# Local attention: the turn of the probabilities of two tiles back, moved in front of the scores of a tile

## What was changed

In each step TensorE first turns the own-window probabilities of tile t-2 and then makes the scores of tile t with slot 0 and, at steps 0 and 1, the projections. Before, the turn stood behind these and in front of slot 1. The other engines' programs are the same.

```diff
                 for t in range(TB + 3):
                     u, v = t - 2, t - 3
-                    if t < TB:
-                        score(t)
-                        renewed_here = stage == "descend" and t == HB
-                        if not renewed_here:
-                            slot(t, 0)
-                    if t < 2:
-                        for n in fills(t):
-                            project(n)
                     if 0 <= u < TB:
                         i = b * TB + u
                         if u == 0:
                             pe.wait_ge(qkv_evac, NG * (b + 1))
                         for g in range(2):
                             pe.wait_ge(probs_made, 2 * i + g + 1)
...
                             for q in range(4):
                                 ins = pe.transpose(ps[4 + g][:, P * q:P * (q + 1)], E[:, u % 3, 4 * g + q, OWN[q % 2]], ident[:])
                             ins.then_inc(p_turned, 1)
+                    if t < TB:
+                        score(t)
+                        renewed_here = stage == "descend" and t == HB
+                        if not renewed_here:
+                            slot(t, 0)
+                    if t < 2:
+                        for n in fills(t):
+                            project(n)
                     if t < TB:
                         slot(t, 0 if renewed_here else 1)
```

## The computation

```python
def local_attn(x, Wqkv, Wout):          # b = 4, n = 1024, W = 64, H = 8, DH = 64
    q, k, v = jnp.split(x @ Wqkv.T, 3, axis=-1)
    q, k, v = map(towin, (q, k, v))
    ke, ve = (expand(k), expand(v))     # window before, own, window behind
    sim = jnp.einsum('bhnid,bhnjd->bhnij', q, ke) * SCALE
    sim = jnp.where(valid[None, None, :, None, :], sim, -1000000000.0)
    attn = jax.nn.softmax(sim, axis=-1)
    o = jnp.einsum('bhnij,bhnjd->bhnid', attn, ve)
    return o.transpose(0, 2, 3, 1, 4).reshape(b, n, H * DH) @ Wout.T

def route(x, routing_token, num_tokens):    # iterated beside the tiles of local attention
    def body(ab, _):
        a, bb = ab
        a = EPS * (logk - jax.nn.logsumexp((s + bb) / EPS, axis=-1, keepdims=True))
        bb = -jax.nn.relu(s + a)
        return ((a, bb), None)
    (a, bb), _ = jax.lax.scan(body, ..., length=NITERS)
    return jax.lax.top_k(jnp.exp((s + a + bb) / EPS), num_tokens)
```

## The kernel as it stood

| what | value |
|---|---|
| median of 3 runs | 943.16 us (934.75 to 944.9) |
| the profiled execution's own time | 945.87 us |
| its span | 944.0 us |
| TensorE matmul busy | 837.7 us (89%) |
| TensorE weight load busy | 726.8 us (77%) |
| VectorE busy | 515.0 us (55%) |
| ScalarE busy | 530.9 us (56%) |
| GpSimd busy | 255.5 us (27%) |
| mean granted TensorE clock | 0.96 of full speed |

### Its profile

The page is one execution under the profiler, slowest core; times in us unless marked ns, Lnnn a source line. Parts: engine busy times, 40 slices in busy tenths (PEclk is TensorE's granted clock), DMA queues, the critical chain, the costliest instruction groups (busy, mean ns, idle before and its releaser), DMA issues. The chain is left out here.

```text
span 944.0 us, 20296 instructions
## 1 busy us (share of the span) xinstructions
PE 837.7 (89%) x7222; PEld 726.8 (77%) x7222; DVE 515.0 (55%) x1453; ACT 530.9 (56%) x2093; POOL 255.5 (27%) x207
## 2 busy tenths in 40 slices
PE   4889998998999996498999989999899898969996
PEld 3679987997998896277787777887788677856774
DVE  2557667676766565643345334453775635543553
ACT  2677757857785883446564447555564256623332
POOL 3023312322331332302441123401342015652000
PEclk9999999999999999599999989999999889989998
DMA  9501100010000001100011000100011003220000
GB/s 267 186 21 35 35 24 17 28 44 2 34 34 23 23 29 40 51 2 1 18 36 41 1 1 29 41 23 1 7 36 52 1 1 129 69 65 10 6 6 12
DMA packets 31685, 34.93 MB, mean 37 GB/s; under 512 B 4144, under 2 KB 29808, under 8 KB 31600
## 3 DMA queue, kind: packets, MB, share of 16 engines
q1 hardware_dynamic: 29920, 30.80, 10.0%
q0 software_dynamic: 960, 2.62, 0.9%
q10 hardware_dynamic: 720, 0.39, 0.2%
HBM read 16.50 MB, written 13.11 MB: 31 GB/s over the span
## 5 line engine op out<-in xcount | busy, mean ns | idle before, releaser
L276 ACT ACTIVATE cross_probs<-psum,cross_mx 128x77 f32<-128x77 f32 x512 | 159.3, 362 | 57.3 <-DVE cross_mx L355 57.2
L711 POOL TENSOR_TENSOR window_E<-window_E,window_wrc 128x768 f32<-128x768 f32 x64 | 92.6, 1466 | 270.3 <-DVE window_wrc L1081 263.6
L202 POOL TENSOR_TENSOR cross_probs<-cross_probs,cross_rc 128x1232 f32<-128x1232 f32 x32 | 72.3, 2261 | 230.9 <-DVE cross_rc L396 230.9
L276 ACT ACTIVATION_READ_ACCUMULATOR cross_probs<-psum,cross_mx 128x1 f32 x512 | 124.6, 243 | 0.0
L779 ACT ACTIVATE window_E<-psum,window_wmx 128x192 f32<-128x192 f32 x256 | 104.0, 442 | 32.4 <-DVE window_wmx L1027 32.4
L510 PE MATMUL psum<-cross_Uhi,cross_pThi 128*128 128x256 f32 x320 | 93.1, 291 | 7.7 <-DVE cross_pTlo L363 7.7
L510 PE MATMUL psum<-cross_Uhi,cross_pTlo 128*128 128x256 f32 x320 | 90.5, 283 | 0.0
L510 PE MATMUL psum<-cross_Ulo,cross_pThi 128*128 128x256 f32 x320 | 90.5, 283 | 0.0
L1173 PE MATMUL psum<-window_ysplit,window_Whi 128*128 128x512 f32 x256 | 80.4, 421 | 4.9 <-DVE window_ysplit L852 2.6
L510 PEld LDWEIGHTS psum<-cross_Uhi,cross_pThi 128*128 128x128 f32 x320 | 60.9, 190 | 9.5 <-issue 6.7
L1027 DVE TENSOR_REDUCE window_wmx<-psum 128x4 f32<-128x768 f32 x64 | 58.2, 951 | 16.3 <-PE psum L1211 15.2
(11 more groups left out here) (247 smaller groups left out, 1998.7 us busy)
## 6 DMA issues: line engine op xcount, KB each, us to landing
all_XR<-x SPq DMA_DIRECT2D x4, 1024.0 KB, 13.0
x_rows<-cross_x1b SPq DMA_DIRECT2D x32, 128.0 KB, 1.7
all_XR<-cross_x1b SPq DMA_DIRECT2D x32, 128.0 KB, 2.0
z_rows<-all_XR SPq DMA_DIRECT2D x32, 128.0 KB, 1.7
out<-window_outb SPq DMA_DIRECT2D x32, 128.0 KB, 1.7
window_Wst<-WqkvT SPq DMA_DIRECT2D x1, 1536.0 KB, 6.2
cross_WqT<-xWqT SPq DMA_DIRECT2D x1, 1024.0 KB, 18.0
cross_Wo<-xWo SPq DMA_DIRECT2D x1, 1024.0 KB, 11.8
```

Of the source, the lines that this page charges most:

```text
L202: pool.tensor_tensor(pr, pr, cols(rc[:, t % 2], M), ALU.mult).then_inc(probs_made, 1)
L276: ins = act.activation(probs[:, t % 4, at], banks_s[j][:, M * hd - c0:M * (hd + 1) - c0], ACT.Exp, bias=mx[:, t % 2, hd:hd + 1], accum_out ...
L711: pool.tensor_tensor(e, e, cols(rc[:, t % 2, 4 * g:4 * g + 4], 3 * W), ALU.mult).then_inc(probs_made, 1)
```

## Measured

The kernel now needs 1.5% more time.

The changed kernel takes 954.7 us (median of 4 runs, 952.15 to 957.07); the kernel before, with one more run beside it, 939.27 us. The ratio is 1.015, with a 95% interval of 1.011 to 1.019, so the change costs 14 us (0.015 x 939.27; 10 to 18 us by the interval). The profile after has a span of 954.6 us, and TensorE is busy for 841.1 us against 837.7. One profiled run against another differs by 10.6 us, less than the medians do: in the profiled run of before the clock was down in a part that the change does not touch (0.88 of full speed from 720 to 778 us; 1.00 in the same part after, from 736 to 790 us).

A forecast was written before the change was run, and what follows sets the result against it. TensorE was taken to bound the kernel where the change acts, without idle time in the steady steps. Added costs of 3.1 + 3.6 + 1.1 = 7.8 us gave 951 us, range 943 to 961.

The forecast's parts named there:

- No gain from ScalarE's earlier copies: Steady steps: ScalarE gets the turned probabilities earlier, but TensorE hardly waits for ScalarE there, so nothing was credited.
- A round trip in each "descend" step from two updates side by side: Steps 3, 5, 6 and 7 of two rows: slot 1 directly behind slot 0 exposes VectorE's sum, 8 x 0.39 = 3.1 us.
- A longer wait at step 2: Step 2 of four rows: VectorE's neighbours' copy comes 0.90 us later, TensorE arrives as before, 4 x 0.90 = 3.6 us.
- The small terms: Step 4 of two rows, 0.2 us each; last row's final evacuation of the projections, 0.7 us; together 1.1 us.
- "I allow some us" for the clock: Behind longer stalls: TensorE's clock may fall, as when first score matmuls took 2.08 us for 1.16; some us, range only.

## Looking back

### Why the prediction was right, and which terms were too small

The main cause: the turn of the probabilities had covered waits of TensorE for VectorE, and in its new place it covers them no longer. In the steady steps of the first two of the four batch rows ("descend"), where TensorE runs small matmuls of the routing between its pieces, it had stood between two such updates, of which the second needs VectorE's answer to the first; now they stand side by side, and a step takes 8.73 us in place of 8.07. At step 2 of each batch row the scores now come about 0.9 us later, and so does VectorE's copy of the neighbours' probabilities, which hangs on them: TensorE's stall there grew from 9.0 to 12.4 us over the four rows, and TensorE's clock, which falls behind this stall, cost more. With the turn put back behind the scores at step 2, and from step 3 on left in front of them but with the first update put between the two, the kernel took 941.54 us against 940.07 us (ratio 0.9998, 0.9974 to 1.0022). So scores that come later do no measurable harm by themselves in the steady steps.

- *No gain from ScalarE's earlier copies.* Right, as far as the times resolve. The prediction said that TensorE hardly waits for ScalarE, so an earlier turn gives nothing. TensorE's listed waits for ScalarE's copies of the weighed values came to 1.7 us in both kernels, and with the costs taken away again the time was that of the kernel before, within some 2 us.
- *A round trip in each "descend" step from two updates side by side, 8 x 0.39 = 3.1 us.* The mechanism was right, the size too small: the step grew by 0.66 us (8.07 to 8.73), 5.3 us in all. The 0.39 us are only the listed idle time. The second update starts 0.77 us after the first, where a piece that does not wait starts 0.25 us after it; that is 0.52 us. The rest is in the pieces around: behind the second update the next piece starts 0.25 us later in place of 0.14, and the turn up to the next piece takes 1.00 us in place of 0.90, while the update ahead of it is followed 0.06 us earlier. With the first update put ahead of the scores, so that they cover the trip, the step went back to 8.07 us and the ratio from 1.0150 to 1.0084.
- *A longer wait at step 2, 4 x 0.90 = 3.6 us.* Right: 9.0 us became 12.4.
- *The small terms, 0.2 us at each of two restarts of the iteration and 0.7 us at the last evacuation of the projections.* Right in kind: the wait at a restart reads 1.93 us in place of 1.83, half of what was estimated, and the wait for the evacuation 0.7 us.
- *"I allow some us" for the clock, in the range alone.* This is the term that was missing from the sum, though the prediction had seen its mechanism. The stall at step 2 was followed by half-speed work in three of the four batch rows before the change and in all four after it. The new order at step 2 alone cost 8.8 us by the medians, of which 4.7 us are waits. Filling the stall with matmuls whose result is not used, with nothing else changed, gave the changed kernel 8.6 us and the kernel before 3 us. Either difference, 4 to 6 us, stands for what the change lost by the clock; it is uncertain by several us.
- *Not foreseen:* in the third and fourth batch row the steady steps grew by 0.10 us (7.79 to 7.89) and 0.20 us (7.25 to 7.45), without a wait. Five steps of each make 1.5 us. This is read from the traces alone: 0.16% is too small for the times, and the intervals neither show nor exclude it.

The terms add up to 5.3 + 3.4 + 0.9 + 5 + 1.5 = 16 us against a measured 14 (10 to 18). The forecast of 951 us came nearer than its sum of 7.8 us deserved, since it started from 943.16 us, and the kernel before has a median of 939.27 with one more run: that much was luck. The outcome that it held likeliest, a time within 1% (0.50), did not come; slower by over 1% (0.41) did. That TensorE was bound by its own work in the steady steps, and that a move without a new instruction can only lose there unless it shortens a wait, was the sound part.

### What to carry to other kernels

Before a piece of work is moved on the bounding engine, ask what it covered in its old place: here it covered the round trip between two dependent small matmuls, and putting the first of them ahead of the scores kept that covered. Ask too what waits for the work that is pushed back: at step 2 a stall hung on it. Price an exposed round trip by the distance from start to start, not by the listed idle time. A stall behind which the clock already falls can cost more than its added length when it grows, and independent work inside it can pay even if its result is thrown away (here 8.6 us in the changed kernel, 3 us in the one before).

### What the runs showed of the hardware

With the stall of 3.19 us at step 2 in the changed kernel the granted clock of step 3 in the second batch row was 0.77, and the first score matmuls took 2.08 us in place of 1.16, that is the lower of the two levels (1.2 GHz) in place of the upper (2.4 GHz). With 2.43 us of that stall filled with matmuls the clock was 1.00 and the same matmuls took 1.16 us. Before the change a stall of 2.61 us there was followed by a clock of 0.78, and in the third batch row one of 1.59 us by 1.00. The Trainium skill, in "TensorE: Matmul & The Clock Gate" (section "What's actually happening"), says that "the default state is throttled, and activity releases the throttle"; the filled stall agrees.

In the fourth batch row a step holds matmuls of 128 rows and of 64 rows. With the turn behind the scores there was one change from 64 to 128 rows and one back; with the turn in front there are two of each, and the step takes 7.45 instead of 7.25 us: 0.09 us more at the turn and 0.10 at the output projection behind the 64x64 scores. In the "descend" rows, where the routing updates, matmuls of 128 rows, stand on both sides of the scores in either order, putting one of them ahead of the scores brought the step back to 8.07 us. The Trainium skill, in "TensorEngine Tiling (Array Packing)" (section "Key Properties"), states that changing the tiling mode drains TensorE. The fourth row's steps agree with it, but the switch was not tried alone, and it is not all: in the third row, where a 128-row matmul of the routing stands on both sides of turn and scores, the number of changes is the same in either order, and the step still grew by 0.10 us. That stays open.
